# Two runs of small matmuls laid one by one among the mixing matmuls

### Which function is being tuned?

```python
# layer 0: x is (8, 96, 256, 256), float32
x = x + conv1x1(attention(depthwise3x3(conv1x1(groupnorm(x)))), proj_w)
# layer 1: a depthwise convolution whose taps are computed from the image itself
v = groupnorm(x)
pooled = mean(v, axis=(2, 3))                      # (8, 96)
h1 = pooled @ w1.T                                 # (8, 24)        "hidden"
h1 = sigmoid(batchnorm(h1))                        #                "gate"
wdyn = (h1 @ w2.T + b2).reshape(8, 96, 3, 3)       # 9 taps         "dynamic"
x = x + depthwise3x3(v, wdyn) + bias
```

### Which lines change?

The 9 dynamic-tap matmuls stood together after the second half of unit 5; now one stands before or after each second mixing matmul of unit 5. The 12 matmuls that spread the taps over 128 partitions stood together after the first half of unit 7; now they stand one by one from the 14th mixing matmul of unit 6 to the 15th of unit 7. The steps around them move by half a unit: "hidden", the gate and "turned" come earlier, and VectorE's copies of the spread taps and its first four bands now stand behind the second half of unit 7. No matmul is added or left out.

```diff
-PE_STATS = {(0, 1): "v_quad", (1, 1): "x1_squares", (2, 1): "means1", (4, 1): "hidden", (5, 1): "dynamic",
-            (6, 1): "turned", (7, 0): "spread"}
-DVE_STATS = {(0, 1): "v_quad", (1, 1): "x1_squares", (2, 1): "scale", (5, 1): "dynamic", (6, 1): "turned",
-             (7, 0): "spread", (7, 1): "bands"}
-ACT_STATS = {2: "std1", 4: "gate"}
+PE_STATS = {(0, 1): "v_quad", (1, 1): "x1_squares", (2, 1): "means1", (4, 0): "hidden", (6, 0): "turned"}
+DVE_STATS = {(0, 1): "v_quad", (1, 1): "x1_squares", (2, 1): "scale", (5, 1): "dynamic", (6, 0): "turned",
+             (7, 1): "spread"}
+ACT_STATS = {2: "std1", 3: "gate"}
+UNIT_MATMULS = STRIPS * UB
+
+def dynamic_taps_at(u, m):
+
+    return [m // 2 + 1] if u == 5 and m % 2 == 1 else [0] if u == 5 and m == 0 else []
+
+SPREAD_AT = {6 * UNIT_MATMULS + 13 + int(i * 1.6): i for i in range(12)}
+
+def spread_parts_at(u, m):
+
+    n = u * UNIT_MATMULS + m
+    return [SPREAD_AT[n]] if n in SPREAD_AT else []
...
+            def dynamic_tap(t):
+
+                if t == 0:
+                    act("gate")
+                    pe.wait_ge(w_2T_loaded, 16)
+                ins = nc.tensor.matmul(bank(4)[0:C, t:t + 1], w_2T[:, t, :], hid[:, :], start=True, stop=True)
+                if t == TAPS - 1:
+                    step(ins)
+
+            def spread_part(i):
+
+                if i == 0:
+                    dve("bias_row")
+                    pe.wait_ge(select_loaded, 16)
+                ins = nc.tensor.matmul(bank(4 + i // 4)[:, i % 4 * C:(i % 4 + 1) * C],
+                                       sel[:, i * 128:(i + 1) * 128], taps_t[:, :], start=True, stop=True)
+                if i == 11:
+                    step(ins)
...
-                    ins.then_inc(mixed, 1)
+                            if j == UB - 1 and s == 2 * h + 1:
+                                ins.then_inc(mixed, 1)
+                            if u < NU:
+                                for t in dynamic_taps_at(u, s * UB + j):
+                                    dynamic_tap(t)
+                                for i in spread_parts_at(u, s * UB + j):
+                                    spread_part(i)
+                    if u == NU:
+                        ins.then_inc(mixed, 1)
...
-                elif part == "bands":
                     for n in range(LEAD):
                         band(n)
```

More of the change, by code:

```diff
@@ L1000, in stats_part @@
                     step(nc.tensor.matmul(bank(6)[0:RED, 0:1], w_1T[:, :], gm1[:, 6:7], start=True, stop=True))
[L1001 to L1006, removed]
                 elif part == "turned":
@@ L1010, in stats_part @@
                     step(nc.tensor.matmul(bank(5)[:, 0:C], const_("ones", C), bias_diag[:, :], start=True, stop=True))
[L1011 to L1017, removed]
             def channel(n):
```

### What did one profiled run look like?

One profiled execution on the slowest core, in us unless ns is written; L12 is line 12 of the kernel. 1 busy time (PEld: TensorE's weight loads), 2 busy tenths in 40 slices (PEclk: granted clock), 3 DMA queues, 4 the chain that ended last, 5 costly groups with the idle time before them and its releaser, 6 DMA issues.

```text
span 1195.7 us, 16038 instructions; the slowest of 8 cores (1191.2 to 1195.7 us)
## 1 busy us (share of the span) xinstructions
PE 1176.0 (98%) x6388; PEld 988.7 (83%) x6388; DVE 977.6 (82%) x1152; ACT 584.4 (49%) x982; POOL 134.3 (11%) x245
## 2 busy tenths in 40 slices
PE   7999999999999999999999999999999999999998
PEld 6888888777777777777777777777799999999998
DVE  3477755699999999999899999998875786777887
ACT  4133333666575756575656666553120444333455
POOL 2011102001010101010101011010200111111100
PEclk9999999999999999999999999999998999999999
DMA  9889975375767566665757575556949888988624
GB/s 238 242 236 253 245 197 154 98 180 147 202 141 192 133 188 157 179 164 155 183 152 171 160 184 141 143 114 141 286 136 247 246 244 249 269 257 248 198 115 162
DMA packets 44170, 225.57 MB, mean 189 GB/s; under 512 B 6940, under 2 KB 8197, under 8 KB 28054
## 3 DMA queue, kind: packets, MB, share of 16 engines
q0 software_dynamic: 20704, 119.95, 39.5%
q1 hardware_dynamic: 23130, 101.53, 30.0%
q10 hardware_dynamic: 262, 3.07, 0.9%
HBM read 147.10 MB, written 77.41 MB: 188 GB/s over the span
## 4 chain that ended last, share of the span: by engine, by line
PE 87%; DVE 9%; ACT 2%; issue 1%; DMA 1%; ACTq 0%; DVEq 0%
PE banks L769 47%; PE banks L1034 15%; PE banks L969 10%; PE banks L785 8%; DVE v_sum_a L1093 4%; DVE v_sum_b L1093 3%; PE banks L754 1%; PE banks L842 1%; DVE x_turned L1079 1%; PE banks L890 1%; PE banks L861 1%; PE banks L821 1%; ACT x_turned L1425 1%; DMA v_x<-in_lag_t 1%; ACT v_last_tap L1491 0%
## 5 line engine op out<-in xcount | busy, mean ns | idle before, releaser
L769 PE MATMUL banks<-x_moving,x_turned 128*128 128x480 f32 x3072 | 750.6, 399 | 0.0
L769 PEld LDWEIGHTS banks<-x_moving,x_turned 128*128 128x128 f32 x3072 | 580.6, 189 | 152.0 <-issue 66.0
L1093 DVE SCALAR_TENSOR_TENSOR v_sum_b<-v_rows_b,v_dw,v_sum_b 96x1024 f32<-96x1024 f32 (+1 forms) x161 | 271.5, 1710 | 14.4 <-ACT v_sum_b L1487 11.8
L1093 DVE SCALAR_TENSOR_TENSOR v_sum_a<-v_rows_a,v_dw,v_sum_a 96x1024 f32<-96x1024 f32 (+2 forms) x168 | 272.9, 1647 | 10.5 <-ACT v_sum_a L1487 7.3
L1607 ACT ACTIVATE y<-banks,bias_all 128x128 f32<-128x128 f32 x384 | 110.0, 370 | 162.4 <-PE banks L1034 160.0
L1425 ACT ACTIVATE x_moving<-x_turned_raw 128x768 fp32r<-128x768 f32 x110 | 87.7, 835 | 117.7 <-PE banks L769 111.6
L1355 DVE TENSOR_TENSOR bands<-constants,spread 128x264 f32<-128x264 f32 x384 | 140.7, 425 | 0.7 <-PE banks L1034 0.2
L785 PE MATMUL banks<-v_x,w_fold 96*96 96x512 f32 x256 | 131.6, 594 | 2.4 <-ACT v_rows_a L1465 2.3
L1079 DVE TENSOR_TENSOR x_turned<-x_turned_raw,x_turned 128x1152 fp32r<-128x1152 f32 x64 | 86.4, 1350 | 54.6 <-ACT x_turned L1425 54.5
L969 PE MATMUL banks<-out_w,v_in 97*128 97x128 f32 x1016 | 124.4, 282 | 0.6 <-DVE x_even L1312 0.6
L969 PEld LDWEIGHTS banks<-out_w,v_in 97*128 97x128 f32 x1016 | 121.0, 199 | 0.8 <-issue 0.7
(11 more groups left out here) (227 smaller groups left out, 661.6 us busy)
## 6 DMA issues: line engine op xcount, KB each, us to landing
x_turned_raw<-in_x_tiles SPq DMA_DIRECT2D x64, 576.0 KB, 6.8
v_x<-in_x POOLq DMA_DIRECT2D x48, 768.0 KB, 11.0
v_in<-v SPq DMA_DIRECT2D x32, 768.0 KB, 8.0
v<-v_last_tap POOLq DMA_DIRECT2D x31, 768.0 KB, 11.8
x_in<-in_x_blocks SPq DMA_DIRECT2D x24, 768.0 KB, 10.6
out<-y POOLq DMA_DIRECT2D x72, 256.0 KB, 7.1
v<-v_sum_a POOLq DMA_DIRECT2D x16, 768.0 KB, 7.7
v<-v_sum_b POOLq DMA_DIRECT2D x16, 768.0 KB, 8.0
```

What stands on the lines that cost most here:

```text
L769: ins = nc.tensor.matmul(bank(k)[:, 0:LAGN], xt[:, slot, start:start + 128], xm[:, p, first:first + 5, :].rearrange("p s c -> p (s c)"), s ...
L1093: return nc.vector.scalar_tensor_tensor(made, rows, v_dw[:, t:t + 1], made, ALU.mult, ALU.add)
```

### How long did it take before?

| What | Value |
|---|---|
| time, median of 3 runs (lowest to highest) | 1197.09 us (1195.99 to 1197.37) |
| the profiled execution: its time, and the span of its slowest core | 1197.51 us, 1195.7 us (core 5) |
| spans of cores 0 to 7 in it | 1194.7, 1193.8, 1194.3, 1194.1, 1194.5, 1195.7, 1191.2, 1192.3 us |
| share of the span: TensorE busy, VectorE busy | 98%, 82% |
| chain of waits that ended last: share on TensorE, on VectorE | 87%, 9% |
| the same chain from 895 to 960 us: share on TensorE's matmuls, on "issue" | 99%, 1.0% |
| 32 mixing matmul instructions of one unit, from 899.31 us | 3.84 us |
| 18 instructions of the dynamic taps, from 903.08 us | 1.68 us |
| mean granted TensorE clock from 900 to 930 us: cores 0 to 3; 5; 4, 6 and 7 | 0.89; 0.83; 0.94 |
| TensorE idle on core 5 between unit 8 and the first channel, from 923.93 us | 0.63 us |
| VectorE's addition of a half unit | 0.97 us |
| VectorE from the start of the dynamic taps' sum to the end of bias_diag, 904.80 to 905.84 us | 1.04 us |

### Faster or slower?

New time over old: 1.0146, so slower.

| | before | after |
|---|---|---|
| time, median | 1197.20 us | 1215.39 us |
| range | 1195.99 to 1197.37 | 1213.38 to 1215.68 |
| ratio (95% interval) | | 1.0146 (1.0131 to 1.0161) |
| spans of the cores, profiled execution | 1191.2 to 1195.7 us | 1203.3 to 1213.9 us |
| mean granted clock of a core, whole span | 0.995 to 0.998 | 0.984 to 0.993 |

The changed kernel is slower by 18.2 us.

A forecast was written before the change was run, and what follows sets the result against it. TensorE was taken to bound the kernel where the change acts; clock regained less two new waits left core 4 setting the end, 1.8 us less in that execution, 2.1 over executions: 1195.0 us, range 1193.2 to 1197.0.

The forecast's parts named there:

- What bounds the kernel: Where the change acts, TensorE: the chain of waits runs on its matmuls for 99% of 895 to 960 us.
- The change removes no matmul, so only what an instruction costs and where TensorE waits can move: In the changed stretch on TensorE: gains only from fewer clock falls, 5.3 us lost on core 5, less two new waits.
- The sum: Whole kernel: clock regained less new waits; core 5 gains 4.1 us, cores 0 to 3 2.1, core 4 0.6.
- Spread out, the small ones take about a third to two fifths of a stretch, so I expect most of the falls to vanish: Units 5 to 7: light matmuls no longer fill a whole stretch, so most falls to half clock go.
- What the falls of before were worth: Half clock behind the 18 tap and 24 spread instructions: 5.3 us lost on core 5, 3.3 on cores 0 to 3.
- The two new waits: TensorE waits about 0.4 us for "turned", and idles 1.4 us before the first channel in place of 0.63.
- The other side: Spread-out light work still lets the clock fall, perhaps for longer, and both waits add: 1198.3 us; chance of slower 0.06.

### Why was the prediction wrong?

The prediction was 1195.0 us, a small gain, with 1193.2 to 1197.0 as its range; the kernel took 1215.39 us.

**Main cause.** Small matmuls of 24 and 9 rows, laid one by one among mixing matmuls of 97 rows, break the overlap of TensorE's weight loads at each of 21 places, and the clock drops to 1.2 GHz and stays there until they are through. With those small matmuls alone made 97 rows deep, at the same places and with the same columns, waits and order, the kernel took 1195.09 us, 20.3 us less. With the same replaced operands cut to 64 rows it took 1217.33 us, so it is the depth, and not the operands' values, that loses the time.

**What bounds the kernel: right.** TensorE's chain sets the end. From the first channel matmul to the end 271.1 to 271.2 us pass before and after, so all that was lost or won ahead of it came through one to one.

**"The change removes no matmul, so only what an instruction costs and where TensorE waits can move": right, and then applied to one half only.** The step that failed is the silent one, that a small matmul costs the same among others as in its run. The sum gave a turn between the two kinds no cost at all, and no reason for it. In the kernel before, where they stood in two runs, 18 tap instructions took 1.61 us and 24 spread ones 2.84. Apart, at the full clock, a turn into a small matmul and out of it cost 0.25 us more with a tap and 0.36 us more with a spread matmul than at equal depth: 9 x 0.25 + 12 x 0.36 = 6.6 us that the sum did not hold. The Trainium skill, "TensorE: Matmul & The Clock Gate", section "LDWEIGHTS (loading the stationary operand)", says that a load's time goes by its columns and not by its depth; inside a run the trace agrees nearly (the 24 spread instructions took 2.84 us at 9 rows, and 2.65 us when made 97 rows deep). It is the change between depths that costs, and not every one: 96, 97 and 128 rows followed each other without a gap in the kernel before. The same page's section "The mechanism" says that a weight load overlaps matmuls in flight only where their row groups (the strips of the array's rows that they use) differ, and, before that, that a load is also pulled ahead when it goes to the background weight buffer. The first of these sentences does not hold for this stream: mixing and small matmuls that were both 97 rows deep used the same rows, and the load for a small one started at 908.38 us, while the mixing matmuls ahead of it ran from 908.24 to 908.65 us. Whether the background buffer is the reason, no run here shows.

**"Spread out, the small ones take about a third to two fifths of a stretch, so I expect most of the falls to vanish": wrong, and the larger part.** The granted clock was at half from 906.1 to 940.2 us on the slowest core, 34.1 us, in place of about 3.6 and 7.1 us for the two falls on the slowest core before, though TensorE read 100% busy. Half of 34.1 is 17.0 us; with 6.6 us of turns and 0.6 us less of a wait (below) that makes 23.0, and the first channel starts 22.6 us later on this core than on the same core of the kernel whose small matmuls are 97 rows deep. The sum is rough, and two errors in it nearly cancel: a turn does not double at the lower clock, so half is too much for the turns, and this core lost another 1.7 us in a fall of 3.4 us from 851.5 us, which the change did not cause. I had argued from how large a share of a stretch is light. With the small matmuls in threes, as many but with 7 turns in place of 21, the kernel took 1201.26 us, and the clock of its cores was at half for between 0 and 13.7 us; with all of them apart but 64 rows deep it took 1217.33. So thinning the light work among the rest brings the gaps, and the clock goes down with them. The Trainium skill's page "TensorE: Matmul & The Clock Gate", section "A second HAM failure mode: psum-queue depth-cycling", tells of frequent micro-idles between groups of matmuls that make the clock swing; the trace agrees only in part: the weight loader was idle for 0.12 us at the full clock and 0.17 to 0.23 us at half, turn after turn, but the matmuls show no idle time, and the clock did not swing, it stayed at half for 34.1 us. How the loss of clock divides between the gaps and the rows that lie idle stays open: 64 rows apart have both, and no run here had gaps at full depth. That neither is the whole of it is seen on single cores: with the small matmuls in threes one core's clock never fell.

**Which part.** The taps alone apart cost 4.0 us (1201.18), the spread alone apart 13.7 us (1210.87); the sum, 17.7, is near the 18.2 of both. That the spread weighs more fits its dearer turns, which stand closer together, and its greater length.

**What the falls of before were worth: about right.** I read 5.3 us of lost clock on the slowest core and expected some 2 us after the new waits. With the runs left where they were and made 97 rows deep the falls went and the kernel took 1194.06 us, 3.0 under before, some 0.35 of it because the runs themselves got shorter; apart at 97 rows it took 1195.09, 2.1 under before. A gain of the forecast size is there once the small matmuls are deep; small depth kept the change from getting it. That 1195.09 lies so near the forecast of 1195.0 is partly chance, as the waits were put too high and the shorter runs not foreseen.

**The two new waits: right in kind, too large, absent in the changed kernel.** I gave 0.4 us for the turned taps and an idle of 1.4 us before the first channel, 0.8 more than before. The numbers that I gave add up to less: 0.97 + 1.04 - 1.83 is 0.18 us, and 4.9 - 3.7 is 1.2. With the small matmuls apart and 97 rows deep, at full clock, that is what came: 0.25 us for the transposing step in place of 0.09 with 0.02 of idle ahead of it, and an idle of 1.22 us in place of 0.63, together 0.8 us in place of 1.2. In the changed kernel TensorE was so slow in unit 8 that VectorE waited for it.

**The other side.** I named the fall that persists, "perhaps for longer", with a chance of 0.06 for a slower kernel, and priced it at 1198.3 us, the 1197.1 of before and 1.2 of waits. The mechanism was half of the truth; the price held the falls at their old length, and turn costs were missing.

### What carries over to other kernels?

Keep shallow matmuls together: each turn from 97 rows to 64, 24 or 9 and back cost 0.25 to 0.36 us here (turns between 96, 97 and 128 rows cost nothing), in a stream whose instructions otherwise start every 0.11 us, and a chain of such turns took the clock to half for up to 34 us. If shallow matmuls must stand in a dense stretch, first see whether zero rows can bring their operands to their neighbours' depth, since a 97-row matmul cost no more than a 9-row one in the run and left the clock at full; that was measured here for time only, on operands full of values that do not give the taps; no run had zero rows, and whether the clock stays full with them is not shown. When TensorE reads 100% busy, compare instructions per microsecond and the weight loader's busy time, not the busy share.

### What did the runs show of the hardware?

- A change from 97 to 64 rows between neighbouring float32 matmuls costs as much as one to 24 or 9: 0.90 us for a tap and four mixing instructions against 0.64 at equal depth, 0.81 us against 0.45 for a spread matmul and two. Changes between 96 and 97 and between 97 and 128 rows cost nothing: the loads overlap, and 32 mixing instructions between channel matmuls take 3.57 us.
- In the kernel before, the clock was down to half behind the run of 24 spread instructions at 9 rows on all eight cores; with the taps alone moved apart, one core ran the same 24 without a fall. With the run made 97 rows deep, on other values, no core had a fall there, and it took 2.65 us in place of 2.84. Nor was there one behind the 18 tap instructions, still of one column, at 97 rows.
- The same kernel can behave differently from core to core: with the small matmuls in threes one core had no fall and others had 6.8 to 13.7 us at half.
- At 1.2 GHz a turn costs more still: a spread matmul and two mixing instructions took 1.39 us, against 0.81 at 2.4 GHz. Four mixing instructions without a turn take about 0.87 us at 1.2 GHz (12 in 2.61), so the turn costs some 0.5 us there in place of 0.36.
